# Slots and gates to ScalarE, epsilon and five drives to Pool, and ranks moved up, in a macaron block with a selective scan

## The edit

- ScalarE writes the slots as integers (cast) and the two gates, which is 0.25 +- 0.25 tanh, in `slots_and_gates`; VectorE did both in `place`. What needs only the ranks (`route`, `fc_pre`) waits for `slot_f_ok`.
- Pool adds epsilon to the variance ahead of its power; VectorE did. The power of the third chunk stands one send earlier on Pool.
- The drives of steps 18, 20, 22, 29 and 31, in chunk 1, are made by Pool, from rows of B that a DMA spreads from DRAM; B is saved there beside C. TensorE doesn't broadcast these.
- The small parts beside the scan's steps stand one step later, Pool's sends too, and the output projection is split over two steps.
- After the scan, TensorE's ranks of the third and fourth chunks stand ahead of more of the shared expert's products, and the fourth chunk's turn behind one more of them.

```diff
 Z_STEP = 8
+POOL_STEPS = (18, 20, 22, 29, 31)
+DVE_STEPS = STEPS - len(POOL_STEPS)
 
...
             return bank[(2 if ph else 5) + q % 2]
+
+        def vector_drives(s):
+
+            return s + 1 - sum(1 for t in POOL_STEPS if t <= s)
 
...
                 sp.wait_ge(c_rows_ok, c + 1)
-                sp.dma_start(c_dram[:, cs], c_rows[STATES:, cs]).then_inc(c_saved[c], 16)
+                sp.dma_start(bc_dram[:, cs], c_rows[:, cs]).then_inc(c_saved[c], 16)
+
+            def spread_b(s):
+                j, c, n = POOL_STEPS.index(s), s // STATES, s % STATES
+                sp.wait_ge(c_saved[c], 16)
+                if j >= 2:
+                    sp.wait_ge(driven_pool, j - 1)
+                sp.dma_start(b_sb[:, j % 2, :], bc_dram[n:n + 1, c * CH:(c + 1) * CH].to_broadcast([P, CH])).then_inc(b_in[j % 2], 16)
 
             def spread_c(c, n, s):
+                if s + 4 in POOL_STEPS:
+                    spread_b(s + 4)
                 if s == 4:
...
                     sp.wait_ge(seen_ok, s - 3)
-                sp.dma_start(c_sb[:, s % 4, :], c_dram[n:n + 1, c * CH:(c + 1) * CH].to_broadcast([P, CH])).then_inc(c_in[s % 4], 16)
+                sp.dma_start(c_sb[:, s % 4, :], bc_dram[STATES + n:STATES + n + 1, c * CH:(c + 1) * CH].to_broadcast([P, CH])).then_inc(c_in[s % 4], 16)
 
...
                 chunk = slice(q * TPC, (q + 1) * TPC)
+                pool.tensor_scalar(std[:, chunk], mv[:, chunk, 1], EPS, None, ALU.add).then_inc(ln_eps, 1)
+                pool.wait_ge(ln_eps, NCH * m + q + 1)
                 pool.tensor_tensor(rstd[:, chunk], std[:, chunk], minus_half[:, :], ALU.pow).then_inc(ln_std, 1)
...
                         times_u((n + 1) // 4)
-                    if c in (1, 2) and n == 8:
+                    if c in (1, 2) and n == 9:
                         inverse_deviation(2, c - 1)
-                    if c == 2 and n >= 10 and n % 2 == 0:
-                        send(1, 0, (n - 10) // 2)
-                    if c == 3 and n in (0, 2, 4, 6, 8):
+                    if c == 2 and n in (11, 13, 15):
+                        send(1, 0, (n - 11) // 2)
+                    if c == 3 and n in (1, 3, 5, 7, 9):
                         send(1, 0, 3 + n // 2)
-                    if c == 3 and n in (10, 12, 14):
-                        send(1, 1, (n - 10) // 2)
+                    if c == 3 and n in (11, 13, 15):
+                        send(1, 1, (n - 11) // 2)
+
+                def drives(s):
+                    j, c = POOL_STEPS.index(s), s // STATES
+                    pool.wait_ge(du_pool, c)
+                    pool.wait_ge(b_in[j % 2], 16 * (j // 2 + 1))
+                    pool.wait_ge(scanned, s - 3)
+                    pool.tensor_tensor(drive[:, s % 4, :], du[:, c * CH:(c + 1) * CH], b_sb[:, j % 2, :],
+                                       ALU.mult).then_inc(driven_pool, 1)
 
...
                     late(c, n)
+                    if s + 3 in POOL_STEPS:
+                        drives(s + 3)
                     pool.wait_ge(scanned, s + 1)
...
                 scan_steps(read_out)
+                inverse_deviation(2, 2)
                 send(1, 1, 3)
-                inverse_deviation(2, 2)
                 send(1, 1, 4)
...
 
+            def slots_and_gates(ph, q):
+
+                act.wait_ge(slot_f_ok, NCH * ph + q + 1)
+                nc.scalar.activation(slot[:, :, chunk(q)], slot_f[:, chunk(q), :].rearrange("p t k -> p k t"), ACT.Copy)
+                act.wait_ge(th_ok, NCH * ph + q + 1)
+                nc.scalar.activation(rows[:, 0, chunk(q), GATE], th[:, chunk(q)], ACT.Identity, bias=quarter[:, 0:1], scale=0.25)
+                nc.scalar.activation(rows[:, 1, chunk(q), GATE], th[:, chunk(q)], ACT.Identity, bias=quarter[:, 0:1],
+                                     scale=-0.25).then_inc(slot_ok, 1)
+
             def second_rows(ph, q):
...
                 turn(0, 3)
+                slots_and_gates(0, 0)
                 second_rows(0, 0)
...
                 act.wait_ge(vec_ok, 1)
+                slots_and_gates(0, 1)
                 shared(0, 0)
                 tangent(0, 2)
+                slots_and_gates(0, 2)
                 shared(0, 1, (0, 1))
...
                 second_rows(0, 2)
+                slots_and_gates(0, 3)
                 second_rows(0, 3)
...
                 def late(q, at):
-                    if at == 13:
+                    if at == 14:
                         apply(2, q)
-                    if at == 15:
+                    if at == 16:
                         turn(2, q)
-                    if at == 16:
+                    if at == 17:
                         second_rows(1, q)
-                    if at == 19:
+                    if at == 20:
                         tangent(1, q)
-                    if 27 <= at < 27 + KH:
-                        copy_pre(q, at - 27)
+                    if at == 27:
+                        slots_and_gates(1, q)
+                    if 28 <= at < 28 + KH:
+                        copy_pre(q, at - 28)
 
...
                 second_rows(1, 2)
+                tangent(1, 2)
                 apply(2, 3)
-                tangent(1, 2)
-                shared_pre(1, (2,))
+                slots_and_gates(1, 2)
                 turn(2, 3)
-                shared_pre(1, (3,))
+                shared_pre(1, (2, 3))
                 second_rows(1, 3)
                 tangent(1, 3)
+                slots_and_gates(1, 3)
                 shared(1, 2)
...
                     ins = nc.vector.bn_aggr(mv[:, t, :], stats[:, t, :])
-                link(ins)
-                nc.vector.tensor_scalar(std[:, chunk(q)], mv[:, chunk(q), 1], EPS, None, ALU.add).then_inc(ln_mv, 1)
+                ins.then_inc(ln_mv, 1)
 
...
 
-                def place(q, parts=range(4)):
+                def place(q, parts=range(3)):
 
...
                         if ph and q == 0:
-                            dve.wait_ge(sent, 16 * TOPK * TILES)
+                            dve.wait_ge(slot_ok, NCH)
                         dve.wait_ge(rank_ps, NCH * ph + q + 1)
...
                         settled()
-                        link(nc.vector.tensor_reduce(slot_f[:, ts, :], hot_rank[:, ts, :, :], AX_X, ALU.add))
-                        nc.vector.tensor_copy(slot[:, :, ts], slot_f[:, ts, :].rearrange("p t k -> p k t"))
-
-                    if 3 in parts:
-                        dve.wait_ge(th_ok, NCH * ph + q + 1)
-                        nc.vector.tensor_scalar(gate[:, ts, 0], th[:, ts], 0.5, 0.5, ALU.mult, ALU.add)
-                        link(nc.vector.tensor_scalar(gate[:, ts, 1], th[:, ts], -0.5, 0.5, ALU.mult, ALU.add))
-
-                        for k in range(TOPK):
-                            ins = nc.vector.tensor_scalar(rows[:, k, ts, GATE], gate[:, ts, k], 0.5, None, ALU.mult)
-                        ins.then_inc(slot_ok, 1)
+                        nc.vector.tensor_reduce(slot_f[:, ts, :], hot_rank[:, ts, :, :], AX_X, ALU.add).then_inc(slot_f_ok, 1)
 
...
             def make_plan(ph):
-                dve.wait_ge(slot_ok, NCH * (ph + 1))
 
...
                         dve.wait_ge(scanned, s - 3)
-                    dve.wait_ge(b_ps, s + 1)
-                    nc.vector.tensor_tensor(drive[:, s % 4, :], du[:, c * CH:(c + 1) * CH], bank[B_BANK[s % 2]][:, :],
+                    dve.wait_ge(b_ps, vector_drives(s))
+                    nc.vector.tensor_tensor(drive[:, s % 4, :], du[:, c * CH:(c + 1) * CH], bank[B_BANK[(vector_drives(s) - 1) % 2]][:, :],
                                             ALU.mult).then_inc(driven, 1)
 
+                def driven_by_now(s):
+                    if s in POOL_STEPS:
+                        dve.wait_ge(driven_pool, POOL_STEPS.index(s) + 1)
+                    else:
+                        dve.wait_ge(driven, vector_drives(s))
+
                 choose, place = routing(1)
...
                 def late(q, at):
-                    if at == 5:
+                    if at == 6:
                         add_mamba(q)
...
-                    if at == 23:
+                    if at == 24:
                         place(q, (2,))
-                    if at == 24:
-                        place(q, (3,))
 
                 def scan(c, n, s):
-                    if s + 1 < STEPS:
+                    if s + 1 < STEPS and s + 1 not in POOL_STEPS:
                         drives(s + 1)
-                    dve.wait_ge(driven, s + 1)
+                    driven_by_now(s)
                     dve.wait_ge(decay_ok, s + 1)
...
                 def broadcast_b(s):
-                    c, n = s // STATES, s % STATES
+                    c, n, i = s // STATES, s % STATES, vector_drives(s) - 1
                     if n == 0:
...
                     else:
-                        pe.wait_ge(driven, s - 1)
-                    nc.tensor.matmul(bank[B_BANK[s % 2]][:, :], pick[:, n, :], parts[:, c * CH:(c + 1) * CH],
+                        pe.wait_ge(driven, i - 1)
```

(78 more changed lines are left out.)

## The program it belongs to

```python
# 2048 tokens of width 128; one FFN's weights serve both halves
x = x + 0.5 * ffn(layernorm(x))          # first FFN
x = x + mamba(layernorm(x))              # selective scan over 2048 tokens, 16 states
x = x + 0.5 * ffn(layernorm(x))          # second FFN

def ffn(x):                              # one shared expert and 8 routed ones, hidden 512
    shared = gelu(x @ Wfc_s + bfc_s) @ Wproj_s + bproj_s
    p, i = top_k(softmax(x @ Wr), 2);  p = p / sum(p)       # two experts a token
    return shared + sum over e of (gelu(x @ Wfc[e] + bfc[e]) @ Wproj[e] + bproj[e]) * gate[:, e]

def mamba(x):                            # 128 channels u (conv, gelu), a gate half z
    dt, B, C = split(u @ W_xproj)        # 8, 16 and 16 columns
    delta = softplus(dt @ W_dt + b_dt)
    h_t[n] = exp(delta_t * A[n]) * h_{t-1}[n] + delta_t * u_t * B_t[n]   # for 16 n
    y_t = sum over n of C_t[n] * h_t[n] + D * u_t
    return concat(y, z) @ W_out
```

## The kernel as it stood

| | |
|---|---|
| median of 3 runs | 468.77 us (465.69 to 470.33) |
| the profiled execution | 467.9 us, its span 465.8 us |
| busy share of the span | TensorE 80%, VectorE 63%, Pool 54%, ScalarE 48% |
| granted clock of TensorE, mean | 0.917 |
| 182 to 230 us (scan, chunk 0) | VectorE 44.27 us busy, Pool 36.06, TensorE 38.05 |
| 230 to 278 us (mostly chunk 1) | VectorE 47.76 of 48 us busy |
| 278 to 300 us | VectorE 20.23 us busy, TensorE 20.76, clock 0.90 |
| 300 to 330 us (end of the scan at 325.6) | VectorE 27.45 us busy, Pool 25.35, TensorE 23.43 |
| after the scan, at 341.8 us | cast to slot 0.17 us, both writes to rows 0.24 us |
| sends of the first FFN | 32, without a gap, 17.10 to 58.4 us |
| sends of chunks 2 and 3, second FFN | 16, without a gap, 342.70 to 363.1 us |

### Profiler output for the unedited kernel

One profiled execution on the slowest core, in us unless ns is written; L12 is line 12 of the kernel. 1 busy time (PEld: TensorE's weight loads), 2 busy tenths in 40 slices (PEclk: granted clock), 3 DMA queues, 4 the chain that ended last, 5 costly groups with the idle time before them and its releaser, 6 DMA issues.

```text
span 465.8 us, 8281 instructions
## 1 busy us (share of the span) xinstructions
PE 372.3 (80%) x2191; PEld 268.2 (58%) x2192; DVE 292.8 (63%) x835; ACT 221.5 (48%) x531; POOL 251.8 (54%) x257
## 2 busy tenths in 40 slices
PE   2889969999991299787969849869699699999950
PEld 1737769989991132322414314423494599999940
DVE  6568124434442967999999998999537134444424
ACT  3344526545651278974435417326524066555520
POOL 5677705545552301499767647878747135555540
PEclk9999979999997589989988988999959999999995
DMA  8613725577653100545735433573003727667708
GB/s 240 199 53 99 235 51 150 150 221 196 200 142 126 65 0 6 82 135 143 168 115 144 130 102 110 143 145 100 29 26 96 246 72 184 200 196 183 224 13 269
DMA packets 47233, 62.71 MB, mean 135 GB/s; under 512 B 7282, under 2 KB 24456, under 8 KB 47200
## 3 DMA queue, kind: packets, MB, share of 16 engines
q1 hardware_dynamic: 42512, 53.85, 42.3%
q0 software_dynamic: 4544, 8.47, 5.1%
q10 hardware_dynamic: 144, 0.00, 0.0%
HBM read 51.60 MB, written 11.62 MB: 136 GB/s over the span
## 4 chain that ended last, share of the span: by engine, by line
PE 28%; DVE 14%; issue 7%; POOL 7%; DMA 6%; ACT 4%; SPq 3%; DVEq 0%; POOLq 0%; ACTq 0%
PE bank L1353 8%; PE bank L1368 8%; POOL place L550 6%; DVE place L1185 5%; DMA place<-c_rows_dram 3%; PE bank L1472 3%; PE bank L1493 2%; DMA back_sb<-back 2%; DVE place L1140 2%; PE bank L1311 2%; DVE xres L897 1%; DVE xres L895 1%; DVE stats L862 1%; PE bank L1345 1%; SPq L379 1%
## 5 line engine op out<-in xcount | busy, mean ns | idle before, releaser
L501 POOL DMA_INDIRECT back<-slot_y,slot_x x78 | 76.5, 981 | 98.4 <-DVE slot_y L1030 78.7
L657 ACT ACTIVATE place<-bank,place 128x128 f32<-128x128 f32 x312 | 89.2, 369 | 85.1 <-PE bank L1353 85.1
L550 POOL TENSOR_TENSOR place<-place 128x512 f32<-128x512 f32 x64 | 81.1, 1275 | 31.5 <-DVE place L1185 29.1
L1353 PE MATMUL bank<-place 128*128 128x128 f32 x624 | 85.6, 283 | 0.1
L1368 PE MATMUL bank<-wproj,place 128*128 x624 | 84.1, 278 | 1.6 <-ACT place L657 0.9
L1185 DVE TENSOR_TENSOR_SCAN place<-bank,place 128x512 f32<-128x512 f32 x64 | 80.6, 1260 | 1.0 <-ACT bank L811 1.0
L1472 PE MATMUL bank<-place,ident 128*128 128x512 f32 x128 | 73.1, 657 | 9.4 <-POOL place L550 9.3
L1353 PEld LDWEIGHTS bank<-place 128*128 128x128 f32 x624 | 78.8, 199 | 0.5 <-DVE place L1018 0.3
L485 POOL DMA_INDIRECT slots<-rows,slot x64 | 64.3, 1005 | 26.4 <-issue 16.6
L1368 PEld LDWEIGHTS bank<-wproj,place 128*128 128x128 f32 x624 | 76.6, 193 | 3.3 <-issue 2.9
L811 ACT ACTIVATE bank<-back_sb,a_neg 128x512 f32<-128x512 f32 x64 | 43.6, 688 | 45.6 <-DVE place L1185 45.3
(11 more groups left out here) (150 smaller groups left out, 434.7 us busy)
## 6 DMA issues: line engine op xcount, KB each, us to landing
place<-in_L_ffn_Wfc_b_dram SPq DMA_DIRECT2D x78, 258.0 KB, 3.3
place<-c_rows_dram SPq DMA_DIRECT2D x64, 256.0 KB, 3.3
slot_x<-slots SPq DMA_DIRECT2D x78, 65.0 KB, 2.7
back_sb<-back SPq DMA_DIRECT2D x8, 512.0 KB, 5.5
back<-slot_y,slot_x POOLq DMA_INDIRECT x78, 3.4
slots<-pad_rows SPq DMA_DIRECT2D x16, 65.0 KB, 1.9
xres<-_attn_hidden_states_dram SPq DMA_DIRECT2D x4, 256.0 KB, 3.8
slots<-rows,slot POOLq DMA_INDIRECT x64
```

The costliest lines, as they stand in the source:

```text
L501: pool.indirect_dma_start(out=back_dram[:, :], out_offset=bass.IndirectOffsetOnAxis(ap=slot_x[:, r, ID:ID + 1].bitcast(I32), axis=0), in_= ...
L550: pool.tensor_tensor(seen[:, s % 4, :], state[:, n, :], c_sb[:, s % 4, :], ALU.mult).then_inc(seen_ok, 1)
L657: ins = nc.scalar.activation(slot_h[:, r % NEAR, h, :], bank[FC_BANK[r % NEAR]][:, h * P:(h + 1) * P], ACT.Gelu_apprx_tanh, bias=slot_w[:, ...
L1353: ins = nc.tensor.matmul(bank[FC_BANK[r % NEAR]][:, h * P:(h + 1) * P], slot_w[:, r, h * P:(h + 1) * P], slot_xT[:, r % NEAR, :], start=Tr ...
```

## On the chip

New time over old: 0.968, so faster.

The changed kernel takes 453.55 us (median of 4 runs, 452.20 to 453.99) against 468.42 us for the kernel before (4 runs, 465.69 to 470.33): a ratio of 0.968, with a 95% interval of 0.963 to 0.974. A second measurement of the same kernel on another occasion gave 453.88 us, ratio 0.972 (0.966 to 0.979). The forecast was 460.5 us with a range down to 456.5 us: the change won 14.9 us, almost twice the 8.3 us that were forecast.

A forecast was written before the change was run, and what follows sets the result against it. The prediction took VectorE to set the pace in the scan stage. Its terms, scan -8, last read-out +0.5, tail -2 and front +1.2, summed to -8.3 us, so 460.5 us, range 456.5 to 466.5 us.

The forecast's parts named there:

- Of 9.7 us taken off VectorE in the scan only 8 us count: Scan stage: 9.7 us of work leaves VectorE, but TensorE, busy 20.8 of 22 us, delivers B late, so -8 us.
- Casts and gates 5.1 us: Scan stage: moving this work off VectorE frees 2.5 us of casts and 2.6 us of four gate writes.
- Five drives 3.4 us: Scan, chunk 1: five drives at 0.67 us leave VectorE, 3.4 us; Pool's spare time of 8 us and more fits them.
- Epsilon 1.2 us in the scan: Scan stage: adding epsilon for two chunks leaves VectorE, 1.2 us.
- Tail -2 us: After the scan: with third chunk's ranks and fourth's turned up, the last chunk's counts stop waiting for TensorE about 2 us sooner.
- +0.5 us for the last read-out: End of the scan: a send now stands before the last read-out, costing 0.5 us.
- Front +1.2 us: Front: slots now come from ScalarE behind its fourth copy, so the first send starts near 18.3 us, +1.2 us.
- The other side: Chunk 1: Pool falls behind, VectorE waits 6.4 us for drives, kernel about 475 us; slower had chance 0.06.

## Afterwards

### Why the prediction was wrong in its size

The direction was right, and the scan was rightly named as the place of most of the gain. But the terms of the sum missed in size, and one stretch was put at nothing. Forecast and measured between the two profiles: scan -8 and -10.1 us, the end of the scan with what follows it (+0.5 and -2) -1.5 and -3.3, front +1.2 and +0.2, ahead of the scan nothing and -1.3.

- *Of 9.7 us taken off VectorE in the scan only 8 us count, since TensorE is nearly fully busy from 278 to 300 us and delivers B late.* **This is the step that failed.** The scan stage fell by 10.1 us, from 129.9 to 119.8. The forecast took TensorE's full load for a limit that would eat part of the gain. It was a consequence: TensorE had stood still 2.24 us because the first of the shared expert's early products, which stand beside the scan, waited for VectorE's gates, with the next broadcast of B queued behind it, and then it had to catch up, at first at 1.2 GHz. The change put these products one step later and let them wait for the reduced slots only. Moving the products alone, in the kernel before, took 2.2 us off the scan (129.9 to 127.7) and VectorE's waits for B from 1.7 to 0.2 us. The low clock alone doesn't make B late: with the products moved, and also with slots and gates back on VectorE in the new kernel, it fell to 0.50 at the same place, and VectorE waited 0.2 us and not at all.
- The 9.7 us themselves were too high: casts and gates (5.4), drives (1.9) and epsilon in the scan (a loss of 0.5) make about 6.8 us. So the term of 8 us came as near as it did partly by luck, since the work was priced 2.9 us too high and the waits that vanished were not counted.
- *Casts and gates 5.1 us.* Right, and the main cause of the outcome: with them back on VectorE the scan took 124.6 us instead of 119.8 and 118.9, and chunks 2 and 3 together 67.2 us against 62.0 and 61.6: 5.2 to 5.6 us. (The forecast set four writes of gates, 2.6 us, beside the 0.24 us of two. Of each two beside Pool only the first was dear, 1.20 us, and the second took 0.16 us.)
- *Five drives 3.4 us.* VectorE gained 2.9 us, start to start, and the net was 1.7 to 2.1 us (chunk 1 took 31.6 us with all drives on VectorE, 29.9 and 29.5 without five of them), since TensorE's B then came 0.6 to 0.8 us late once. The forecast priced Pool's time for the drives and not the DMA for their rows: with five rows of B to spread, a row of C took 6.1 us to land in chunk 1 instead of 3.3, and Pool's read-outs began up to 3.4 us after their scans instead of 0.08. VectorE never waited for a drive itself.
- *Epsilon 1.2 us in the scan.* The 1.2 us were two very different additions, 1.06 us beside a read-out in chunk 1 and 0.17 us in chunk 2. Off VectorE, it saved 1.0 us in chunk 1, and 1.5 us went there again, as two small operations of VectorE waited for Pool, which was later by the addition. Ahead of the scan, where nothing was counted, the stretch fell by 1.3 us: 45.4 and 45.3 us in both profiles of the old kernel's order, 44.1 to 44.2 in all five with the addition on Pool, 45.1 with it put back. So 0.9 us of it is epsilon's, and the rest wasn't separated.
- *Tail -2 us, and +0.5 us for the last read-out.* Together -3.3 us (41.7 to 38.4), although the last read-out cost 1.05 us rather than 0.5 (it ended 1.93 us after the scan before, 2.98 us after). The forecast had read the counts' wait as one of order, which was right, and had followed only SyncE's queue. The third chunk's sends began 3.0 us earlier (17.1 and 14.1 us after the scan), which was needed as much. TensorE had stood idle 2.58 us ahead of the fourth chunk's turn (its transposition), with the third chunk's ranks behind it, and then ran at 1.2 GHz till 347 us. With the old order put back into the new kernel the idle time, a lower clock (0.69 for 4 us) and 4.5 to 5.0 us came back. The order was most of it: the eight products ahead of the ranks lost 0.6 us to the lower clock, while VectorE's wait for the ranks grew from 0.22 to 3.44 us.
- *Front +1.2 us.* The first send came 1.1 us later, and the first load of tiles too, but the first add of expert results only 0.2 us in this pair of profiles. Over all eight profiles, the three with slots on VectorE have it at 149.0 to 150.3 us, the five with slots on ScalarE at 149.9 to 151.6, means 149.6 and 151.0. The term is probably real, and below what one pair can show.
- *The other side, Pool falling behind in chunk 1 with VectorE waiting for its drives:* Pool did fall behind with its read-outs, by up to 3.4 us, but what reached VectorE was one wait of 0.6 to 0.8 us for B.

By size: -5.4 casts and gates, -2.2 the products' place, -1.9 drives, -3.3 tail, -1.3 ahead of the scan make 14.1 of the 14.5 us between the two profiles. The products' place was measured in the kernel before alone. The parts aren't quite additive: the old order behind the scan cost more in the new kernel (4.7) than the pair shows. With epsilon put back the kernel was 4.3 us slower; the stretch ahead of the scan has 0.9 of it, the held-up addition of chunk 2 0.8, and in chunk 1, 1.7 to 2.1 us longer, VectorE waited 3.0 us for B once a row of C had landed late.

### What to carry to other kernels

A fully busy engine inside a stage need not be its limit: look at what it did just before, since one in-order wait on another engine can leave it a backlog that looks like overload and that goes when the waiting instruction stands one step later. Small operations of VectorE that share time with Pool should be priced from the rows where Pool is busy (1.2 us for a cast of 128x8, not 0.17), and ScalarE's cast didn't pay that price. Work moved to another engine brings its inputs along: the rows of B for Pool's drives delayed the rows of C for its read-outs. Compare stages between profiles rather than whole times: the scan's stages repeated within 0.5 us while the time ahead of them moved by 2.6 us.

### What the runs showed of the hardware

- An elementwise instruction on Pool holds up some VectorE operations on SBUF for as long as it lasts: scaling of 128x128 took 1.38 us instead of 0.34, a cast of 128x8 1.23 instead of 0.17. The scan and the drives, which read a bank, took the same with or without an elementwise instruction of Pool's beside them (1.27 and 0.66 to 0.67 us). ScalarE's cast of the same tile took 0.20 to 0.21 us all eight times in the kernel after.
- TensorE's granted clock fell to 1.2 GHz during or right behind waits of 2.2 to 3.1 us (in the kernel before at 276 and 337 us, with epsilon back on VectorE at 247 us), but in the kernel after also once during a wait of 1.43 us, at 243 us. In the tail of the kernel after its longest wait was 1.3 us, and the clock stayed full; with all drives on VectorE it fell twice there, behind waits of 1.3 us. The longest wait by itself doesn't tell.
- Five more rows of B spread by DMA, 1.3 MB, raised the DMA share of chunk 1 from 0.54 to 0.97 while the traffic only rose from 137 to 157 GB/s, and a row of C took 6.1 us to land there (median) instead of 3.3. With the five rows gone the share was 0.49 at 136 GB/s. The share is no measure of bytes moved: in chunk 3, where no row of B is spread, it lay between 0.58 and 0.79 in five profiles at 148 to 149 GB/s. What sets it isn't shown.
